# ScalarE copies the shared output, VectorE adds the rows later, GpSimd's two operations of a step change places

**Profiler page.** The page is one execution under the profiler, slowest core; times in us unless marked ns, Lnnn a source line. Parts: engine busy times, 40 slices in busy tenths (PEclk is TensorE's granted clock), DMA queues, the critical chain, the costliest instruction groups (busy, mean ns, idle before and its releaser), DMA issues.

```text
span 374.2 us, 9639 instructions
## 1 busy us (share of the span) xinstructions
PE 334.8 (89%) x2568; PEld 300.5 (80%) x2568; DVE 255.6 (68%) x998; ACT 194.5 (52%) x548; POOL 213.9 (57%) x235
## 2 busy tenths in 40 slices
PE   5899799999999999898799999999988899999910
PEld 3568678888888989787689999999877799999800
DVE  5988986989898999665556766566533236666640
ACT  2125366556464646564346777777544456556500
POOL 2011146576767676755564788787677702767780
PEclk9999999999999999999999999999999999999965
DMA  5949985121221111112789999996545546554110
GB/s 146 301 128 314 323 240 187 56 93 56 85 84 60 62 60 62 60 62 74 211 254 287 299 305 301 286 288 173 162 139 168 165 123 153 177 172 127 37 36 7
DMA packets 47366, 59.14 MB, mean 158 GB/s; under 512 B 6042, under 2 KB 35188, under 8 KB 47316
## 3 DMA queue, kind: packets, MB, share of 16 engines
q1 hardware_dynamic: 40532, 41.53, 38.5%
q0 software_dynamic: 6416, 16.88, 12.8%
q10 hardware_dynamic: 368, 0.13, 0.1%
HBM read 36.95 MB, written 21.56 MB: 156 GB/s over the span
## 4 chain that ended last, share of the span: by engine, by line
PE 62%; DVE 14%; issue 8%; POOL 5%; DVEq 4%; ACT 4%; DMA 1%; POOLq 0%; ACTq 0%
PE bank L681 13%; PE bank L657 12%; PE bank L571 7%; PE bank L558 5%; PE bank L572 3%; PE bank L503 3%; PE bank L488 3%; PE bank L504 3%; PE bank L489 3%; PE bank L528 3%; DVEq L349 2%; POOL rstdb L769 2%; POOL out_dram L773 2%; DVE pay L1333 2%; PE bank L515 1%
## 5 line engine op out<-in xcount | busy, mean ns | idle before, releaser
L882 ACT ACTIVATE hid<-bank,wb 128x128 f32<-128x128 f32 x312 | 89.0, 368 | 47.7 <-PE bank L657 44.0
L657 PE MATMUL bank<-x1T,wb 128*128 128x128 f32 (+1 forms) x624 | 83.9, 277 | 4.7 <-issue 4.3
L681 PE MATMUL bank<-w2all,hid 128*128 x624 | 85.2, 279 | 1.9 <-DVE pay L1333 0.8
L753 POOL DMA_INDIRECT slot_rows<-pay,sidx x64 | 67.8, 1059 | 32.1 <-issue 16.2
L657 PEld LDWEIGHTS bank<-x1T,wb 128*128 128x128 f32 x624 | 75.8, 192 | 7.5 <-issue 7.5
L681 PEld LDWEIGHTS bank<-w2all,hid 128*128 128x128 f32 x624 | 75.8, 192 | 5.9 <-issue 5.3
L773 POOL DMA_INDIRECT out_dram<-pay x64 | 63.5, 992 | 19.3 <-issue 13.0
L1327 DVE SCALAR_TENSOR_TENSOR pay<-bank,pay 128x128 f32<-128x128 f32 (+1 forms) x78 | 27.2, 348 | 42.6 <-PE bank L681 41.0
L744 POOL TENSOR_TENSOR rstd<-ve,half 128x4 f32<-128x4 f32 x16 | 17.6, 1098 | 62.3 <-DVE nm L999 62.3
L571 PE MATMUL bank<-s,hsb 128*128 128x128 f32 x256 | 41.1, 283 | 2.9 <-ACT hsb L835 2.3
L1333 DVE SCALAR_TENSOR_TENSOR pay<-bank,pay 128x128 f32<-128x128 f32 (+1 forms) x78 | 26.5, 339 | 19.5 <-issue 14.4
(11 more groups left out here) (200 smaller groups left out, 550.5 us busy)
## 6 DMA issues: line engine op xcount, KB each, us to landing
wb<-pair_weights SPq DMA_DIRECT2D x64, 258.0 KB
pay<-slot_rows SPq DMA_DIRECT2D x37, 136.0 KB
xg<-in_L_attn_u_dram SPq DMA_DIRECT2D x16, 256.0 KB, 4.0
wb<-expert_weights SPq DMA_DIRECT2D x28, 129.0 KB
pair_weights<-wall SPq DMA_DIRECT2D x2, 903.0 KB, 8.7
pair_weights<-wall SPq DMA_DIRECT2D x2, 774.0 KB, 10.4
pair_weights<-wall SPq DMA_DIRECT2D x2, 645.0 KB, 9.0
pair_weights<-wall SPq DMA_DIRECT2D x2, 516.0 KB, 7.8
```

The source lines that it names most:

```text
L657: last = mm(ps_h[v][k][:, b * P:(b + 1) * P], wb[m % DW][:, k, b * P:(b + 1) * P], columns[k], start=True, stop=True)
L681: last = mm(ps_y[v][:, k * P:(k + 1) * P], hid[v][:, k, b, :], w, start=b == 0, stop=b == HB - 1)
L753: pool.indirect_dma_start(rows_d, bass.IndirectOffsetOnAxis(ap=sidx[:, t:t + 1], axis=0), row(t).bitcast(I32), None).then_inc(scattered if ...
L882: last = act.activation(hid[v][:, k, b, :], ps_h[v][k][:, b * P:(b + 1) * P], ACT.Gelu, bias=wb[m % DW][:, k, HID + b:HID + b + 1])
```

**Old kernel.**

| what | value |
|---|---|
| time, median of 3 runs | 376.62 us |
| profiled execution: its own time, its span | 376.03 us, 374.2 us |
| granted TensorE clock, mean | 0.98 of full speed |
| busy of the span: PE, DVE, ACT, POOL | 334.8 (89%), 255.6 (68%), 194.5 (52%), 213.9 (57%) us |
| chain that ended last, of the span | PE 62%, DVE 14%, issue 8%, POOL 5%, DVEq 4%, ACT 4% |
| the same chain, 318 to 374 us | issue 22.7%, POOL L773 12.4%, DVEq L349 11.5%, POOL L769 11.2%, DVE L1333 5.4% |
| 200 to 240 us, full blocks | PE busy 40.00 of 40.00, DVE 25.74, ACT 29.49 |
| there, DVE's wait for PE ahead of L1327 in a turn | 0.75 us |
| ACT copying a 128x512 bank (L821), next to DVE L1115 | 0.56 us, 0.68 us |

**Computes.**

```python
x = L0_attn_u                                  # 32 sequences x 256 x 128, 8192 tokens
x = _layernorm(x + attn(x))                    # a linear recurrence, then a map back
# ffn: router, top 2 of 8 experts, one shared expert
router_probs = softmax(flat @ router_w + router_b)
topk_probs, topk_idx = top_k(router_probs, 2)
sh = gelu(flat @ sw1 + sb1)
shared_out = sh @ sw2 + sb2
h1 = gelu(einsum('td,edh->teh', flat, rw1) + rb1)
expert_out = einsum('teh,ehd->ted', h1, rw2) + rb2
mixed = einsum('ted,te->td', expert_out, weights)
x = _layernorm(x + shared_out + mixed)
```

**Change tried.**

`summed` is gone from VectorE. ScalarE copies the shared expert's bank alone into S_AT (`shared_rows`), one step later in loop order, at the head of its step. In the second stage the first multiply-add now adds to x in place (X_AT) and the second to the shared part (S_AT), without the wait between them outside the 14 left-over turns. A third addition, 128x128 from and to SBUF, adds the two for each of the 64 slots; the statistics wait for it. In GpSimd's step `skipped` now stands ahead of `inverse_root`.

```diff
--- before.py
+++ after.py
@@ -306,7 +306,7 @@
         xsT_ps, xt_sb, h_ps, h_sb, y_ps, z1_sb, y_sb, st_sb, ag_sb, mvb_sb, rstdb_sb, yo_sb = (
             sem(n) for n in ("xsT_ps", "xt_sb", "h_ps", "h_sb", "y_ps", "z1_sb", "y_sb", "st_sb", "ag_sb", "mvb_sb",
                              "rstdb_sb", "yo_sb"))
-        y_out = sem("y_out")
+        x_sb, y_out = sem("x_sb"), sem("y_out")
 
         block = ctx.enter_context(nc.Block())
 
@@ -340,6 +340,10 @@
         def row(n):
 
             return pay[:, n, :]
+
+        def first_sum(n):
+
+            return pay[:, n, X_AT:X_AT + P]
 
         def summand(n):
 
@@ -756,10 +760,10 @@
             for i in STEPS:
                 if group(i, LAG + 1) is not None:
                     scatter(i - LAG - 1)
+                if group(i, -1) is not None and i + 1 >= FRONT:
+                    skipped(i + 1)
                 if group(i, 1) is not None:
                     inverse_root(i - 1)
-                if group(i, -1) is not None and i + 1 >= FRONT:
-                    skipped(i + 1)
 
             def inverse_roots(m):
                 pool.wait_ge(mvb_sb, m + 1)
@@ -835,6 +839,14 @@
                     last = act.activation(hsb[v % 2][:, b, :], ps_sh[:, b * 2 * P:(b + 1) * 2 * P], ACT.Gelu, bias=sb1c[:, b:b + 1])
                 last.then_inc(sh_sb, 1)
 
+            def shared_rows(g):
+
+                act.wait_ge(sy_ps, 2 * g + 2)
+                if g >= FRONT:
+                    act.wait_ge(pre_sb, g - FRONT + 1)
+                act.copy(pay[:, g * TPG:(g + 1) * TPG, S_AT:S_AT + P],
+                         ps_sy[:, :].rearrange("p (t d) -> p t d", d=P)).then_inc(xs_sb, 1)
+
             def weight_columns(j):
                 act.wait_ge(w9T_ps, j + 1)
                 reused(act, sy_ps, 4 * (j - 1))
@@ -847,6 +859,8 @@
 
             for i in STEPS:
                 s = group(i, LAG)
+                if group(i, LAG + 1) is not None:
+                    shared_rows(i - LAG - 1)
                 if s is not None:
                     shared_hidden(2 * s)
                 if i % 2 and group(i, 5) is not None:
@@ -1107,13 +1121,6 @@
                 yield
                 dve.wait_ge(slots_sb, j + 1)
                 dve.tensor_copy(sidx[:, j * PT:(j + 1) * PT], slots[:, :]).then_inc(slot_sb, 1)
-                yield
-
-            def summed(g):
-                dve.wait_ge(sy_ps, 2 * g + 2)
-                tiles = slice(g * TPG, (g + 1) * TPG)
-                TT(pay[:, tiles, S_AT:S_AT + P], ps_sy[:, :].rearrange("p (t d) -> p t d", d=P), pay[:, tiles, X_AT:X_AT + P],
-                   ALU.add).then_inc(xs_sb, 1)
                 yield
 
             tlink, _ = linker(tab_step)
@@ -1277,12 +1284,10 @@
                         in_turns(some(pair[0], 4))
                     if i - LAG == 2 * FIRST:
                         in_turns(some(first_table, 6))
-                if group(i, LAG) is not None:
-                    if i - LAG == NG - 2:
-                        in_turns(block_table(1))
-                    if i - LAG == NG - 1:
-                        in_turns(bin_bounds())
-                    in_turns(summed(i - LAG))
+                if i - LAG == NG - 2:
+                    in_turns(block_table(1))
+                if i - LAG == NG - 1:
+                    in_turns(bin_bounds())
 
             in_turns(left_rows())
             in_turns(left_bins())
@@ -1300,12 +1305,12 @@
                     rows_at = dve.snap(at & (8191 ^ (E - 1)), min_val=0, max_val=REST * ROW)
                     ready[m, k] = flat[:, S_AT:][:, bass.ds(rows_at, P)], flat[:, G_AT:][:, bass.ds(at, 1)]
                 elif n < FULL:
-                    ready[m, k] = summand(n), row(n)[:, P_AT + k:P_AT + k + 1]
+                    ready[m, k] = summand(n) if k else first_sum(n), row(n)[:, P_AT + k:P_AT + k + 1]
                 elif k == 0:
                     at = word(dve, n)
                     for u, a in enumerate((at >> 3, at)):
                         e = dve.snap(a & (E - 1), min_val=0, max_val=E - 1)
-                        ready[m, u] = summand(n), row(n)[:, G_AT:G_AT + E][:, bass.ds(e, 1)]
+                        ready[m, u] = summand(n) if u else first_sum(n), row(n)[:, G_AT:G_AT + E][:, bass.ds(e, 1)]
 
             for k in range(2):
                 look_up(0, k)
@@ -1329,16 +1334,23 @@
                 yield
                 if m + 1 < MB:
                     look_up(m + 1, 0)
-                dve.wait_ge(z1_sb, m + 1)
+                if extras(m):
+                    dve.wait_ge(z1_sb, m + 1)
                 dve.scalar_tensor_tensor(out=sum_b, in0=ps_y[v][:, P:2 * P], scalar=gate_b, in1=sum_b,
                                          op0=ALU.mult, op1=ALU.add).then_inc(y_sb, 1)
                 yield
                 if m + 1 < MB:
                     look_up(m + 1, 1)
+                n = slot(m)
+                if n is not None:
+                    dve.wait_ge(z1_sb, m + 1)
+                    dve.wait_ge(y_sb, m + 1)
+                    TT(summand(n), first_sum(n), summand(n), ALU.add).then_inc(x_sb, 1)
+                    yield
 
             def stats_of(n):
                 m, k = PLACE[n]
-                dve.wait_ge(y_sb, turn_of(n) + 1)
+                dve.wait_ge(x_sb, n + 1)
                 dve.bn_stats(stb[m % 2][:, k, :], summand(n)).then_inc(st_sb, 1)
                 yield
                 dve.wait_ge(st_sb, n + 1)
```

**After the run.** Slower: a run takes 5.7% more time than it did.

The changed kernel takes 398.41 us (median of 4 runs, 396.95 to 398.59) against 376.63 us: ratio 1.0571, 95% interval 1.0546 to 1.0596, so 21.8 us slower.

The account below looks back on a forecast made before the run. TensorE was taken to bound the steady first stage, VectorE the drain and last 27 turns: 376.6 - 2 (drain) + 5.7 (third addition) + 0.3 (end) = 380.6, taken as 380.2 us as the drain may give more, range 376.5 to 383.5.

Parts of the forecast that it names:

- VectorE relieved of an addition gains nothing in the steady first stage, as TensorE is full: Steady first stage: taking L1115 off VectorE frees 0.7 us a group but shortens nothing, with TensorE busy 50.00 of 50 us.
- ScalarE, at 27.28 of 50 us, has room for a copy: Steady first stage: ScalarE, busy 27.28 of 50 us, can take a copy of about 0.6 us.
- The same holds for GpSimd's exchange: Steady first stage: putting GpSimd's product ahead of its root shortens nothing that ends last, and there is room for it.
- The drain gives 2 us back: Last five or six steps of the first stage: VectorE decides there, so losing its 0.69 us addition returns about 2 us.
- The third addition costs 0.23 us in each of the last 27 turns, nothing in the 37 full blocks: Second stage: 0.35 - 0.12 = 0.23 us a turn, 6.2 us over 27 turns, less about 0.5 us; full blocks absorb it.
- the wait for GpSimd's root that it fills: Last 27 turns: a 0.25 us wait in every second turn, filled by the new addition, takes 0.12 us a turn off its cost.
- The whole second stage was put at 6.0 us more: Second stage: 5.7 us more from the third addition in the last 27 turns, plus 0.3 us at the very end.
- the two multiply-adds no longer wait for each other: Second stage: the freed wait between the two multiply-adds gives nothing, as table reading already fills it.

**Why the prediction was wrong.**

The main cause of the 21.8 us (398.41 against 376.63 us, where 380.2 us was forecast) is a ring of waits between GpSimd and ScalarE in the first stage, worth about 10 us. The scatter of a group now waits for ScalarE's copy. Behind the scatter in GpSimd's fixed order stand the product and the root, ScalarE's normalisation waits for the root, and ScalarE's next copy stands behind the normalisation. One way round takes 11.0 us where TensorE needs 10.1 us for its work of a step. With the scatter put last in GpSimd's step and nothing else changed the kernel took 388.45 us instead of 398.41; with the copy put ahead of the normalisation instead, 390.11 us.

- "VectorE relieved of an addition gains nothing in the steady first stage, as TensorE is full": the premise held for the kernel before, busy 50.00 of 50.00 us, and VectorE's relief did not show. But a full TensorE set the pace only as long as nothing else took longer than its 10.1 us a step. The new ring takes 0.9 us more, and the changed kernel has TensorE at 46.77 of 50.
- "ScalarE, at 27.28 of 50 us, has room for a copy": this is the step that failed. Room in busy time was taken for room in order. The copy is cheap (0.49 us in the chain), yet it releases four scatters of 5.1 us in front of a root on which the next copy depends. Nothing in the busy shares shows that; the order of the loops does. Before, VectorE released the scatter about 1.8 us before GpSimd came to it in a steady step (addition done at 130.78 us, scatter at 132.60), so GpSimd's order alone set its start and no ring bound.
- "The same holds for GpSimd's exchange" (the 1 + D product ahead of the root costs nothing that ends last): it failed too, for two reasons. With the two operations exchanged and nothing else changed the kernel before took 381.42 us, 5.0 us more, since the product (1.28 us) now runs beside VectorE's routing chain, where an instruction of 0.22 us lasts 1.57 us, until the product ends. Together with the ring it costs more: with the exchange alone undone the changed kernel took 385.73 us, 12.7 us less. By estimate the ring is then 11.02 - 1.28 = 9.7 us, below TensorE's step of 10.1; eight steady steps took 81.3 us, against 87.6 in the changed kernel and 80.7 in before.
- "The drain gives 2 us back" (the last five or six steps of the first stage, without VectorE's addition): it gave nothing back and cost more. With the three additions alone, VectorE copying, the first stage ended at 193.8 us (before 193.3); with ScalarE copying and GpSimd's old order it ended at 197.6 us. The wait for VectorE's rank work (0.40 us) did go, but the scatter waited 3.45 us for ScalarE's copy and held the last root, 9.8 us behind the one before it instead of 6.9, and TensorE waited longer for ScalarE's Gelu. A part of these 3.8 us may be the clock, which stood at 0.50 from 156.4 to 159.8 us there. In the changed kernel that wait reached 2.69 us, and the clock at half from about 175 to 185 us stretched what followed.
- "The third addition costs 0.23 us in each of the last 27 turns, nothing in the 37 full blocks": right in mechanism, and the size came out by two errors that cancel. The last 27 turns grew from 49.61 to 55.54 us, 5.93 / 26 = 0.228 us a turn; the full blocks by 0.45 us in all. But the addition is 0.29 us, not 0.35, and the wait for GpSimd's root that it fills was there in 5 of the turns, 1.3 us in all or 0.05 us a turn, not in every second one, 0.12 us a turn. The whole second stage was put at 6.0 us more and is 5.7 us longer; with the additions alone the kernel took 382.86 us, 6.4 us more. It also gave nothing that the two multiply-adds no longer wait for each other: the table reading of about 0.5 us still stands ahead of the second.

The timeline of the changed kernel in one of those turns shows the addition (L1348) between the second multiply-add and the statistics:

```profile
355.42 0.35 DVE L1339 SCALAR_TENSOR_TENSOR pay<-bank,pay 128x128 f32<-128x128 f32 x1 [0.50 <-issue]
...
355.88 0.29 DVE L1348 TENSOR_TENSOR pay<-pay 128x128 f32<-128x128 f32 x1
...
356.34 0.29 DVE L1354 BATCH_NORM_STATS2 stb<-pay 128x6 f32<-128x128 f32 x1
...
357.48 0.35 DVE L1339 SCALAR_TENSOR_TENSOR pay<-bank,pay 128x128 f32<-128x128 f32 x1 [0.51 <-issue]
```

This turn is 357.48 - 355.42 = 2.06 us long. Single turns differ (1.61 to 2.53 us before, 1.88 to 2.37 us now), so the mean over the 26 intervals counts: 2.14 against 1.91 us. The wait for GpSimd's root is gone from all of them.

The parts add up: third addition 6.4, exchange beside VectorE 5.0, ring 10.0 us, in all 21.4 of 21.8 us. The ring's 10 us, read as the changed kernel against the one with the scatter last, lie to 1.3 us ahead of the eight steady steps, to 3.6 us in them (87.6 against 84.0 us) and to 5.2 us behind them, up to the second stage. No run has the ring without its effect on the clock. An estimate bounds that part: the first stage of the changed kernel had 17.1 us at half clock, that with the scatter last 6.8, and work at half clock takes about twice as long (eight router matmuls 1.51 us against 0.79), so at most about (17.1 - 6.8) / 2 = 5 of the 10 us is the clock, and the rest is waiting.

**What to carry to other kernels.**

Before work is moved to an engine with room, follow the ring: what does the moved instruction release, what stands behind that in its engine's order, and does the moved instruction's own engine wait for it before it comes to the next one? Add up that ring and hold it against the step of the bounding engine, in the drain too, where its steps are shorter (with GpSimd's old order, the ring of 9.7 us cost 0.6 us in the eight steady steps and some 3 us in the drain); a spare 45% of busy time says nothing about it. And "that engine is idle there" is not enough for placing an instruction on GpSimd: look at what VectorE does at the same moment, and whether TensorE waits for it.

**What the runs showed of the hardware.**

- The VectorE instruction beside GpSimd's 1.28 us product did not slow down in proportion; it ended with the product. With the exchange alone in the kernel before, a 128x64 instruction of the routing chain (L1049) took 1.57 us instead of 0.22 (ends 110.44 and 110.35 us), in the changed kernel 0.91 instead of 0.21 us (L1053, from 42.05 us, beside the product of 41.60 us, which ends at 42.87).
- Between the end of ScalarE's copy and the start of the scatter that it releases lie 0.8 us (121.14 to 121.95 us), more than the copy takes.
- In the changed kernel the granted clock fell from 1.00 to 0.50 at 45.6 us, inside a pause of TensorE of 2.67 us (ending at 46.89), and at 175.3 us, behind one of 2.69 us (ending at 174.42). It stayed there for 6.8 and 10.2 us, the second time with TensorE always busy.
- The length of the pause did not decide it alone: at the first of the two places a pause of 1.98 us left the clock at 1.00 in the kernel before, and the same pause of 1.98 us was followed by 3.4 us at 0.50 (47.2 to 50.6 us) with the three additions alone.
